# One transformer layer: the first batch's late queries and keys placed by identity products, W2's transform in four pieces, the mixing stage reordered with filler products

### What is the reference?

```python
def layer(x):                                   # x: (4, 512, 256)
    x = x + layernorm(attention(layernorm(x)))
    return x + layernorm(ffn(layernorm(x)))

def attention(x):
    q, k, v = split(x @ w_qkv.T + b_qkv, 3)     # 16 heads of 16
    q, k = rope(q, pos), rope(k, pos)
    p = softmax(where(causal, q @ k.T * 16 ** -0.5, -inf))
    return (p @ v) @ w_out.T + b_out

def ffn(x):                                     # W1, W3: (1024, 256), W2: (256, 1024)
    return fwht(silu(x @ W1.T) * (x @ W3.T)) @ W2.T
```

### Which lines change?

Four things change.

- First batch, second half: `send(1)`, `fetch_k(1)` and `fetch_q(1)` are gone. GpSimd builds sets of identity columns (`chooser`, in the space of W3's low part); TensorE multiplies them with `qk_s` (`pick`, 12 of them, each of four products with 256 columns), and ScalarE and VectorE copy the results in turn to `q_t` and `k_t` (`place`). `PICKS_BEFORE` gives the score unit that each stands before.
- W2's transform is cut into four pieces of four products, each with its own wait and its own scaled copy; the other parts of the preparation, and the selector's copies, move to other units.
- The step lists of the mixing stages are reordered. `i0` is new: two products of 512 columns each into bank 3, whose result nobody reads. There are 12 of them in `MIX` and two in `MIX_LAST`.
- Score units are spread otherwise over the feed-forward (`UNITS_AFTER`), VectorE's gate products shift by some units (`GATE_LATER`), and `ROOT_AFTER` and `TAIL_AFTER` change.

```diff
...
 TAIL_BANKS = [6 + n % 2 for n in range(TAIL)] + [7]
-TAIL_AFTER = {2: (0, 1), 3: (1, 3), 4: (3, 4), 5: (4, 5), 6: (5, 6), 7: (6, 7)}
+TAIL_AFTER = {2: (0, 1), 3: (1, 2), 4: (2, 4), 5: (4, 5), 6: (5, 6), 7: (6, 7)}
...
 MIX = {
-    "PE": """q0 o0 o1 n0 n1 o2 o3 y0 b0 n2 y1 n3 y2 q1 r0 y3 b1 q2 b2 r1 q3 r2 b3 r3 H0 H1 u0 H2 u1 H3
-        u4 u2 u3 u5""".split(),
-    "ACT": """n0 q0 n1 n2 n3 b0 q1 S b1 r0 q2 r1 q3 b2 r2 N0 b3 r3 N1 H0 N2 H1 N3 H2 H3 u3""".split(),
-    "DVE": """o0 d0 o1 d1 l0 o2 o3 d2 d3 s0 l1 c0 l2 s1 v0 r0 l3 s2 s3 c1 t0 r1 R0 v1 R1 R2 R3 t1 c2 w0
-        r2 c3 r3 t2 w1 L0 L1 L2 t3 L3""".split(),
-    "POOL": """e0 e1 v0 v1 e2 w0 e3 w1""".split(),
+    "PE": """q0 o0 o1 n0 o2 o3 n1 y0 b0 n2 y1 n3 y2 q1 b1 r0 q2 y3 b2 r1 q3 r2 i0 i0 i0 b3 i0 i0 i0 H0
+        r3 H1 i0 i0 i0 u0 H2 u1 i0 i0 i0 H3 u4 u5 u2 u3""".split(),
+    "ACT": """S n0 n1 q0 n2 n3 b0 q1 r0 b1 q2 b2 r1 q3 r2 b3 N0 N1 H0 N2 r3 H1 H2 N3 H3 u3""".split(),
+    "DVE": """o0 d0 o1 d1 l0 o2 o3 d2 d3 s0 l1 l2 c0 s1 v0 l3 s2 r0 R0 c1 R1 t0 r1 w0 s3 v1 c2 t1 R2 r2
+        t2 R3 w1 c3 r3 L0 L1 t3 L2 L3""".split(),
+    "POOL": """e0 v0 e1 e2 v1 w0 e3 w1""".split(),
 }
 FIRST_MIX = {
-    "PE": """q0 q1 r0 q2 q3 r1 b0 r2 b1 b2 b3 r3""".split(),
-    "ACT": """q0 q1 q2 r0 q3 r1 b0 b1 b2 r2 r3 b3""".split(),
-    "DVE": """c0 r0 c1 r1 t0 c2 c3 r2 t1 r3 t2 t3""".split(),
+    "PE": """q0 q1 q2 r0 r1 b0 q3 b1 r2 b2 b3 r3""".split(),
+    "ACT": """q0 q1 q2 r0 r1 q3 b0 b1 b2 r2 b3 r3""".split(),
+    "DVE": """c0 r0 c1 c2 t0 r1 t1 r2 c3 r3 t2 t3""".split(),
     "POOL": """e0 e1 e2 e3""".split(),
 MIX_LAST = {
-    "PE": """o0 o1 n0 n1 o2 y0 n2 o3 y1 n3 y2 y3 H0 H1 u0 H2 u1 u4 H3 u2 u3 u5""".split(),
-    "ACT": """n0 n1 n2 n3 N0 S N1 N2 N3 H0 H1 H2 H3 u3""".split(),
-    "DVE": """o0 d0 o1 d1 l0 o2 d2 l1 s0 o3 l2 d3 l3 s1 s2 v0 s3 R0 R1 v1 w0 R2 R3 w1 L0 L1 L2 L3""".split(),
+    "PE": """o0 o1 n0 n1 o2 y0 n2 o3 y1 n3 y2 i0 y3 H0 H1 i0 u0 H2 u1 u4 H3 u2 u3 u5""".split(),
+    "ACT": """n0 n1 n2 n3 N0 S N1 H0 N2 H1 N3 H2 H3 u3""".split(),
+    "DVE": """o0 o1 d0 d1 l0 o2 l1 d2 s0 o3 d3 l2 s1 v0 l3 s2 R0 R1 s3 v1 w0 R2 R3 w1 L0 L1 L2 L3""".split(),
     "POOL": """v0 v1 w0 w1""".split(),
...
-UNITS_AFTER = [(0, 0, 0), (4, 2, 0), (1, 1, 0), (5, 1, 0), (7, 2, 0), (2, 1, 0), (5, 2, 0), (3, 2, 0), (0, 0, 3)]
+UNITS_AFTER = [(0, 0, 0), (3, 2, 0), (4, 0, 0), (4, 2, 0), (6, 3, 0), (3, 1, 0), (4, 1, 0), (5, 0, 0), (0, 0, 3)]
 STEPS, EARLY_UNITS = feed_forward_steps(UNITS_AFTER)
 AHEAD = [(1, 0), (1, 1)]
+GATE_LATER = [-2, 0, -1, 0, 3, -1, 1, -1]
+def vector_steps(steps):
+    out = list(steps)
+    for a, later in enumerate(GATE_LATER):
+        at = out.index(("gate", a, 0))
+        out.pop(at)
+        moved = 0
+        while moved < abs(later) and 0 < at < len(out):
+            step = out[at] if later > 0 else out[at - 1]
+            if step[0] in ("gate", "z"):
+                break
+            moved += step[0] == "unit"
+            at += 1 if later > 0 else -1
+        out.insert(at, ("gate", a, 0))
+    return out
 PROBS = 10
-FIRST_SELECTOR = {2: 0, 3: 2}
-BUTTERFLIES_BEFORE = [0, 4, 13]
-FIRST_W2_PARTS = {"split": 18, "transform": 33, "words": 36, "high": 38}
-ROOT_AFTER = 5
+FIRST_SELECTOR = {2: 27, 3: 38}
+PICKS = 12
+PICKS_BEFORE = [0, 0, 0, 7, 8, 9, 10, 11, 11, 11, 11, 11]
+BUTTERFLIES_BEFORE = [0, 3, 4]
+FIRST_W2_PARTS = {'split': 10, 'transform': [22, 25, 26, 29], 'words': [23, 31, 31, 32], 'high': 34}
+ROOT_AFTER = 9
...
+        chooser = w3_s[:, 1, :, :].rearrange("p c n -> p (c n)")
+        choose_q = [chooser[:, n * 384:n * 384 + 384].rearrange("p (a m) -> p a m", a=4) for n in range(2)]
+        choose_k = [chooser[:, 768 + n * 576:768 + n * 576 + 576].rearrange("p (a m) -> p a m", a=4) for n in range(2)]
         maxima = sb("maxima", [P, 2, HEADS])
...
                     c = halves(half)
-                    sp.wait_ge(S["scratch_in" if half == 0 else "scratch_in_late"], (b + 1) * 80)
+                    sp.wait_ge(S["scratch_in" if half == 0 else "scratch_in_late"], (b + 1 - half) * 80)
                     for e in range(2):
...
                 sp.wait_ge(S["v_done"], b * TILES + TILES)
+                if b == 0:
+                    fetch_q(0)
+                    return
                 if early_send:
                     fetch_q(0)
-                    if b == 0:
-                        sp.wait_ge(S["qk_in"], 48)
                     send(1)
...
                 if kind == "scores" and qt == TILES // 2 and heads[0] == 0:
-                    pe.wait_ge(S["qk_in_late"], (b + 1) * 48)
+                    if b == 0:
+                        pe.wait_ge(S["placed_act"], PICKS // 2)
+                        pe.wait_ge(S["placed_dve"], PICKS // 2)
+                    else:
+                        pe.wait_ge(S["qk_in_late"], b * 48)
                 if before:
...
+            def idle_products(count):
+                for _ in range(count):
+                    pe.matmul(ps[:, 3, :], wqkv_s[:, 0, 0, 0:P], wqkv_s[:, 0, 1, 0:512], start=True, stop=True)
             def ahead_of(order, m, kind):
...
                         pe.wait_ge(S["qk_l"], (b + 1) * TILES + len(ahead_of(order, m, "r")))
-                    if m[0] == "q":
+                    if m[0] == "i":
+                        pe.wait_ge(S["normed"], b * TILES + TILES)
+                        idle_products(2)
+                    elif m[0] == "q":
                         qkv(b + 1, t)
...
-            def transform():
+            def pick(n):
+                if n == 0:
+                    pe.wait_ge(S["picks_made"], 1)
+                    pe.wait_ge(S["qk_l"], TILES)
+                    pe.wait_ge(S["v_copied"], TILES)
+                if n >= 4:
+                    pe.wait_ge(S["placed_act" if n % 2 == 0 else "placed_dve"], (n - 4) // 2 + 1)
+                for i in range(2):
+                    if n < PAIRS // 2:
+                        pair, chunk = 2 * n + i, (2 * n + i) // 4
+                        columns = [t[:, pair % 4, :] for t in choose_q]
+                    else:
+                        head = 2 * (n - PAIRS // 2) + i
+                        chunk = CH + head // 8
+                        columns = [t[:, head // 2 % 4, HEAD_ROWS * i:HEAD_ROWS * i + QK_ROWS] for t in choose_k]
+                    for part in range(2):
+                        ins = pe.matmul(ps[0:QK_ROWS, n % 4, i * DIM:i * DIM + DIM], columns[part],
+                                        qk_s[:, part, chunk, TOKENS // 2:TOKENS], start=(i == 0 and part == 0),
+                                        stop=(i == 1 and part == 1), skip_group_check=True)
+                ins.then_inc(S["picked"], 1)
+            def transform(piece):
                 pe.wait_ge(S["had_made"], 1)
                 pe.wait_ge(S["w2_l"], 2)
-                for c in range(HCH):
+                for c in (2 * piece, 2 * piece + 1):
                     for part in range(2):
...
             for n in range(N_UNITS):
+                for p in range(PICKS):
+                    if PICKS_BEFORE[p] == n:
+                        pick(p)
                 score_unit(0, n, FIRST_UNIT_BANKS)
-                if n == FIRST_W2_PARTS["transform"]:
-                    pe.wait_ge(S["v_copied"], TILES)
-                    transform()
+                for piece in range(4):
+                    if n == FIRST_W2_PARTS["transform"][piece]:
+                        pe.wait_ge(S["v_copied"], TILES)
+                        transform(piece)
             pe.wait_ge(S["made_sel"], 4)
             pe.wait_ge(S["ones_made"], 1)
-            pe.wait_ge(S["transformed_words"], 1)
+            pe.wait_ge(S["transformed_words"], 4)
             for b in range(BATCHES - 1):
...
+            def place(n):
+                act.wait_ge(S["picked"], n + 1)
+                to = (q_t[0:QK_ROWS, 2 * n:2 * n + 2, TOKENS // 2:TOKENS] if n < PAIRS // 2 else
+                      k_t[0:QK_ROWS, 2 * n - PAIRS:2 * n - PAIRS + 2, TOKENS // 2:TOKENS])
+                act.activation(to, ps[0:QK_ROWS, n % 4, :].rearrange("p (a t) -> p a t", a=2), ACT.Copy)\
+                   .then_inc(S["placed_act"], 1)
             def select(n):
...
             for n in range(N_UNITS):
+                for p in range(0, PICKS, 2):
+                    if PICKS_BEFORE[p] == n:
+                        place(p)
                 score_unit(0, n, FIRST_UNIT_BANKS)
...
                     act.activation(w2_s[:, 0, :, :].rearrange("p c n -> p (c n)"), mixed_w2, ACT.Copy).then_inc(S["w2_h"], 1)
-                if n == FIRST_W2_PARTS["words"]:
-                    act.wait_ge(S["transformed"], 1)
-                    act.activation(raw_w2, ps[:, 0:4, :].rearrange("p a n -> p (a n)"), ACT.Copy, scale=W2_SCALE)\
-                       .then_inc(S["transformed_words"], 1)
+                for piece in range(4):
+                    if n == FIRST_W2_PARTS["words"][piece]:
+                        act.wait_ge(S["transformed"], piece + 1)
```

(55 more changed lines are left out.)

### What does the profiler show before the change?

The page is one execution under the profiler, slowest core; times in us unless marked ns, Lnnn a source line. Parts: engine busy times, 40 slices in busy tenths (PEclk is TensorE's granted clock), DMA queues, the critical chain, the costliest instruction groups (busy, mean ns, idle before and its releaser), DMA issues.

```text
span 491.7 us, 7737 instructions
## 1 busy us (share of the span) xinstructions
PE 406.4 (83%) x2786; PEld 334.9 (68%) x2786; DVE 282.7 (57%) x921; ACT 219.4 (45%) x332; POOL 179.3 (36%) x300
## 2 busy tenths in 40 slices
PE   5656396899599998997799989996899989838992
PEld 4445265459499985576699965585799965527992
DVE  7649377637646678267357677267367782451114
ACT  5436127744423248824423268533333378232221
POOL 5416532733512325614222246325032255132232
PEclk9985557999679999999599999998699999968996
DMA  7676700100785000202981002004950002000001
GB/s 227 221 194 192 171 0 1 45 1 1 204 220 133 1 2 20 67 2 92 231 199 36 2 0 87 1 1 155 239 122 2 1 0 87 0 2 0 1 1 43
DMA packets 35462, 36.94 MB, mean 75 GB/s; under 512 B 2016, under 2 KB 34528, under 8 KB 35424
## 3 DMA queue, kind: packets, MB, share of 16 engines
q1 hardware_dynamic: 35424, 36.45, 26.9%
HBM read 21.76 MB, written 14.68 MB: 74 GB/s over the span
## 4 chain that ended last, share of the span: by engine, by line
PE 58%; DVE 14%; ACT 8%; POOL 8%; issue 6%; DMA 4%; SPq 1%; POOLq 0%; DVEq 0%; ACTq 0%
PE ps L283 32%; PE ps L475 7%; PE ps L463 7%; PE ps L491 6%; DMA q_t<-qk_scratch 3%; ACT probs L704 2%; DVE masked_scores L1011 2%; POOL rstd_z L839 1%; PE ps L525 1%; DVE rot L998 1%; ACT L755 1%; ACT xy L752 1%; POOL w_s L927 1%; PE ps L432 1%; DVE qk_s L972 1%
## 5 line engine op out<-in xcount | busy, mean ns | idle before, releaser
L1011 DVE CUSTOM_DVE_ANT_0 masked_scores<-ps,mask_row 128x128 bf16<-128x128 f32 (+3 forms) x256 | 113.4, 487 | 53.3 <-PE ps L463 53.3
L283 PE MATMUL ps<-xt,w_s 128*128 128x256 f32 x768 | 113.6, 298 | 5.1 <-DVE xt L972 5.1
L283 PEld LDWEIGHTS ps<-xt,w_s 128*128 128x128 f32 x768 | 107.1, 205 | 7.2 <-DVE xt L972 6.9
L463 PE MATMUL ps<-k_t,q_t 96*128 96x128 f32 (+3 forms) x256 | 75.8, 385 | 18.6 <-DMA q_t<-qk_scratch 14.8
L866 POOL TENSOR_TENSOR hid_s<-gate,hid_s 128x512 fp32r<-128x512 f32 x32 | 41.2, 1288 | 120.5 <-ACT hid_s L716 120.5
L704 ACT ACTIVATE probs<-ps 128x1280 f32<-128x1280 f32 x64 | 76.6, 1237 | 11.3 <-PE ps L475 10.4
L463 PEld LDWEIGHTS ps<-k_t,q_t 96*128 96x128 f32 x256 | 47.0, 217 | 29.4 <-DVE maxima L1011 10.2
L475 PEld LDWEIGHTS ps<-q_t,k_t 128*128 128x128 f32 x256 | 44.6, 196 | 30.9 <-ACT probs L704 15.0
L475 PE MATMUL ps<-q_t,k_t 128*128 128x512 f32 (+3 forms) x256 | 54.7, 340 | 4.4 <-ACT probs L704 2.7
L283 PE MATMUL ps<-w_s,hid_s 128*128 128x256 f32 x384 | 54.1, 286 | 3.2 <-POOL hid_s L866 3.2
L283 PEld LDWEIGHTS ps<-w_s,hid_s 128*128 128x128 f32 x384 | 51.1, 193 | 4.3 <-POOL hid_s L866 3.6
(11 more groups left out here) (111 smaller groups left out, 504.5 us busy)
## 6 DMA issues: line engine op xcount, KB each, us to landing
qk_scratch<-qk_s SPq DMA_DIRECT2D x32, 256.0 KB, 3.5
k_t<-qk_scratch SPq DMA_DIRECT2D x16, 384.0 KB, 5.4
q_t<-qk_scratch SPq DMA_DIRECT2D x8, 768.0 KB, 8.7
qk_scratch<-qk_s SPq DMA_DIRECT2D x8, 512.0 KB, 3.2
xa<-in_x SPq DMA_DIRECT2D x4, 512.0 KB, 9.6
xy<-in_x SPq DMA_DIRECT2D x4, 512.0 KB, 3.6
out<-xy SPq DMA_DIRECT2D x8, 256.0 KB, 2.4
o_t<-in_w SPq DMA_DIRECT2D x1, 1024.0 KB, 10.3
```

The source lines that it names most:

```text
L283: ins = eng.matmul(o, lhs(i), rhs(j), start=first and n == 0, stop=last and n == 2, skip_group_check=skip)
L463: ins = pe.matmul(o[:, i * keys:(i + 1) * keys], q_t[0:QK_ROWS, h // 2, qt * P:qt * P + P], k_t[0:QK_ROWS, h, 0:keys], start=(i == 0), sto ...
L1011: ins = dve.tensor_tensor_reduce(masked_scores[:, SCORE_NO[n] % 2, i * keys:(i + 1) * keys], ps[:, banks[n], i * keys:(i + 1) * keys], mas ...
```

### How fast was the old version?

| what | value |
|---|---|
| time, median of three runs (lowest to highest) | 493.75 us (491.78 to 494.93) |
| the profiled execution: its time, its span | 493.44 us, 491.7 us |
| TensorE busy (products) | 406.4 us, 83% |
| TensorE weight loads | 334.9 us, 68% |
| VectorE, ScalarE, GpSimd busy | 282.7, 219.4, 179.3 us |
| TensorE's granted clock, mean | 0.89 |
| chain that ended last, by engine | PE 58%, DVE 14%, ACT 8%, POOL 8%, issue 6%, DMA 4% |
| VectorE copy of one 128x512 bank (mean) | 692 ns |

### What happened to the run time?

New time over old: 0.9638, so faster.

The changed kernel takes 475.88 us (474.11 to 476.67, four runs), beside 493.70 us of the kernel before on the same chip: a ratio of 0.9638, with a 95% interval of 0.9615 to 0.9661. Its profiled execution took 476.22 us, with a span of 474.3 us; TensorE's mean granted clock rose from 0.89 to 0.948.

What follows compares the result with a forecast made beforehand. Two places decide: TensorE idle for the first batch's second half through memory, and mixing stages waiting on small VectorE, ScalarE and GpSimd steps. Net 4 us plus 12 us gives 16 us gained: 478 us, range 468 to 488.

Steps and rivals of the forecast that it cites:

- 12 us for the mixing stages: Three mixing stages with a next batch: 4 us gained in each, 2.5 from fillers and 1.5 from a reordered turn.
- 4 for the first batch: First batch: 2 us from products replacing store and fetch, 3 us from the transform's pieces, 1 us lost to choosing columns.
- The first part: Each mixing stage: filler products hold TensorE's clock and shorten its half-clock work; 2.5 us gained.
- the half-clock work that they speed up: Each mixing stage: 6.82 us of TensorE work at half clock shrinks by up to 3.4 us if fillers hold the clock.
- hidden in 6.53 us of idle time: Each mixing stage: 24 filler products, about 5.3 us at full clock, fit inside TensorE's 6.53 us of idle time.
- The strongest way to slower: Mixing: clock falls despite fillers, which outgrow idle time by 4.1 us a stage; with 2 us for choosing columns, 508 us.
- The second part: Each mixing stage: turning the normalised rows before the last rotated tile on TensorE gains 1.5 us.
- 3 and 2 were forecast: First batch: 3 us from the transform no longer starving VectorE as one block, 2 us from products replacing store and fetch.
- lose 1 us to the choosing columns: First batch's start: GpSimd builds these ahead of its weight split, which the first projection needs; 1 us lost.
- the moved gates give nothing: Moved gates, like the last batch's few fillers, gain nothing, since TensorE is already full there.

### Why was the prediction right, and where its sum was not?

The kernel was forecast at 478 us, 468 to 488, and measured at 475.88 us. The main cause, a little under half of the gain of 17.8 us, is the order of the mixing stages' steps. With the changed kernel's lists put back as before and no fillers it took 484.9 us, with the new lists and no fillers 477.0 (7.9 us less), and with fillers as well 475.9. The other half came from the first batch and from small gains in the attention and feed-forward stages. The kind of gain and its places were forecast rightly; that the total came within 2 us is in part luck. The forecast added 12 us for the mixing stages, 4 for the first batch and nothing elsewhere. By marks in the timelines (the first score, the first transposed scores, the first turn of an attention's output, the first up product) it was 9.9 us in the three mixing stages up to the first up product, 2.5 in the first batch and 5.1 elsewhere.

Mixing, 12 us forecast for three stages against 9.9: the size was nearly right and its split was wrong. The step that failed is "I take 2.5 us, and 1.5 for turning the normalised rows before the last rotated tile", for each stage. The first part was for the fillers, the products whose result nobody reads. They did hold the clock at 1.00, but all four groups stand in the chain, 5.55 us a stage. Leaving them all out let the clock fall to a mean of 0.58 and cost only 1.1 us in the time of the whole kernel (477.0 us, with intervals that overlap) and 2.7 us by the marks of the three stages, where 7.5 were forecast. The forecast had counted the half-clock work that they speed up, and had called them hidden in 6.53 us of idle time; without them the new order leaves 4.98 us idle in the same 20 us of the second stage. The strongest way to slower, fillers that outgrow the idle time because the clock falls all the same, happens in part in the old lists: there the first of four groups runs at half the clock, and the fillers cost 3.3 us (484.9 to 488.2).

The second part priced a smaller move. With the last rotated tile put ahead of the first normalised rows again each stage took 0.9 us longer up to the first up product, not 1.5, and the kernel 476.3 us, no loss that the time shows. Two other moves carry more. VectorE closes the first pair's second statistics before it goes on to the second pair; put behind it, the kernel took 481.4 us, 5.6 more, with GpSimd idle for 4.76 us in a stage and the last rotation waiting in its list. And the Silu table's load of 1.28 us stands ahead of the stage and no longer between two copies; put back there, the kernel took 480.0 us, 4.1 more. With fillers in, these two would make 9.7 of the 12.3 us that the lists are worth, if they add; they were not put back together, and the statistics were put somewhat further back than the old list had them. The load's move needs the rest of the order: made alone in the old lists it gave nothing (485.0 against 484.9 us), because the values' copy, which stands ahead of the copy that had waited for the load, then waited for TensorE's values product. The statistics' move was not tried alone in the old lists, nor was GpSimd's new list put back alone. The forecast named neither of the two moves, though the load stood in the chain of waits with its 1.28 us.

The Trainium skill ("ScalarE: Activation LUTs", "What ACT_TABLE_LOAD costs") gives 1283 ns for a load and about 1380 ns for a drain at every switch. The traces agree with the first, 1.28 us, and show no wait for the second here: in the second stage of the kernel before, the copy ahead of the load ended 0.01 us before it, and the next copy started 1.49 us after its start.

First batch, 4 us net: 2.5 us in the changed kernel's profile, 3.0 to 5.9 in seven others with the same first batch, so the size held. Its terms: from the first score to the first transposed ones, 36.96 us became 33.52 with the transform's pieces and the moved preparation but the second half through memory, and 31.11 with the identity products in place of that way: 3.4 and 2.4 us, where 3 and 2 were forecast. That the two agree so well is luck of the mark: up to the first mixing stage the same kernels give 1.5 and 4.6 us. The start was forecast to lose 1 us to the choosing columns, an estimate without a row behind it. The first projection did come 1.1 us later; the first score came 3.4 us later in the changed kernel's profile, but between 0.2 us earlier and 1.6 us later in the seven others. In the time as a whole the products are not shown to gain: with the second half through memory the kernel took 477.2 us, within the intervals. Its profile reaches the first mixing stage at 107.9 us, 1.5 to 4.8 us later than the eight profiles with the products.

The gains elsewhere were not forecast. The last mixing stage became 1.4 us shorter by its new list: with the list put back it took 17.82 us, with the new list and no fillers 16.42. The attentions became 1.6 us shorter, and the feed-forward stretches about 0.8 us each with the old lists and no fillers, where "the moved gates give nothing" was said. Which of the spread units, moved gates, roots and tails does it was not tried.

### What carries over to other kernels?

When several engines work through fixed lists, look for the step on which two chains cross (here a root on GpSimd that stood ahead of a rotation) and for a wait of known length in the middle of the chain (here a table load), and move those; a move that removes one wait may show nothing until the next step's order is changed as well. Products that only keep TensorE's clock up gave 1.1 us in one order of steps and cost 3.3 us in another; put a filler into the sum at its own length in the chain, not only at the clock that it gives. Before the terms of a forecast are trusted because the total came out, leave each one out alone: here the total was right with its largest term, the fillers' 7.5 us, at 1.1 to 2.7.

### What did the runs show of the hardware?

The same first batch ran in eight profiles, and its start differed from one to the next. TensorE sat idle for 2.23 to 3.36 us ahead of the first projection, which came 1.0 to 1.1 us later than before. In three of them the clock stayed at 1.00 from 16 to 18 us and the first six products took 1.65 or 1.66 us; in the five others it was down to between 0.50 and 0.65 there and the six took 1.83 to 2.92 us. That fall does not by itself decide when the first score comes: three of the five have scores at 41.0 to 41.7 us and the other two at 42.7 and 44.6, and the three at full clock at 41.4 to 42.9. What does was not found. So one profile of a first stage can be off by 3 us. From the first score to the first transposed ones the eight took 30.5 to 32.5 us, and from there on the attention 30.5 to 31.4 us.

The table load took 1.28 us wherever it stood, and six products of 512 columns added 1.38 to 1.40 us to the chain at a clock of 1.00 and 2.56 us at 0.50.
